# Activated rows of the expert stage transposed by transfers from SP's queue instead of by TensorE

## What was changed

`ga` is split in SBUF now: ScalarE writes the high f16 part `gah`, VectorE the low part `gal`. SP issues two transposing transfers per tile (128 x 512, f16) from SBUF to SBUF, into `gaTh` and `gaTl`, of which there are two each. TensorE's four transposes are gone, and the down product takes its eight products with the high part first and the four with the low part after a wait of their own. ScalarE's order is the high part of tile i+2, the output of tile i+1, the silu of tile i+3. SP's row loads and scale loads are placed behind the transfers, and the clearing transfers (`fill`) are interleaved with those of the first tiles.

```diff
-        EARLY_BUFFERS, LATE_BUFFERS = Carve(FREE_B), Carve(FREE_Z)
+        EARLY_BUFFERS, LATE_BUFFERS = Carve(FREE_B), Carve(-(-FREE_Z // 8) * 8)
         xin = [EARLY_BUFFERS((D,)) for _ in range(2)]
         meta = [EARLY_BUFFERS((XW - D,)) for _ in range(6)]
         xTh, xTl = ([EARLY_BUFFERS((DC, 128), f16) for _ in range(2)] for _ in range(2))
         gs = EARLY_BUFFERS((F,))
+        gaTh, gaTl = ([LATE_BUFFERS((FC, 128), f16) for _ in range(2)] for _ in range(2))
         ga = [LATE_BUFFERS((F,)) for _ in range(2)]
-        gaTh, gaTl = LATE_BUFFERS((FC, 128), f16), LATE_BUFFERS((FC, 128), f16)
+        gah, gal = LATE_BUFFERS((F,), f16), LATE_BUFFERS((F,), f16)
...
+            def turn(i, par):
+                if later(i, 1):
+                    sp.wait_ge(s["m_y_ps"], i - 1)
+                    sp.sem_inc(s["m_sent"], 1)
+                sp.wait_ge(s["m_gah"], i + 1)
+                sp.sem_inc(s["m_sent"], 1)
+                sp.dma_start_transpose(gaTh[par], gah).then_inc(s["m_aTh"], 16)
+                sp.wait_ge(s["m_gal"], i + 1)
+                sp.sem_inc(s["m_sent"], 1)
+                sp.dma_start_transpose(gaTl[par], gal).then_inc(s["m_aTl"], 16)
...
-            def m_load(i, k, use):
+            def m_rows(i, k, use):
 
                 r = sp.value_load(tile_in[0:1, ds(i, 1)], min_val=0, max_val=PADROW)
                 sp.wait_ge((s["m_xT_ps0"], s["m_xT_ps1"])[k % 2], use + 1)
                 sp.dma_start(xin[k % 2], x_rows[ds(r, 128), 0:D]).then_inc((s["m_x0"], s["m_x1"])[k % 2], 16)
+
+            def m_meta(i, k, use):
+
+                r = sp.value_load(tile_in[0:1, ds(i, 1)], min_val=0, max_val=PADROW)
                 sp.wait_ge((s["m_sc0"], s["m_sc1"])[k % 2], use * 16 - 16)
                 sp.dma_start(meta[k], x_rows[ds(r, 128), D:XW]).then_inc(s[f"m_meta{k}"], 16)
...
+            turn(0, 0)
...
+            fill(0, 1)
+            turn(1, 1)
+            fill(2, 3)
             load_rows(4, first * REGION + 512)
+            turn(2, 0)
             load_meta(4, 0, first * REGION + 512)
+            fill(4, 5)
+            load_rows(5, first * REGION + 640)
+            turn(3, 1)
+            load_meta(5, 1, first * REGION + 640)
             fill(6, 7)
-            load_rows(5, first * REGION + 640)
-            load_meta(5, 1, first * REGION + 640)
+            turn(4, 0)
             sp.wait_ge(s["m_fill"], 16 * (NE + 1))
             sp.wait_ge(s["b_scat"], 16 * 2 * QT * B)
             sp.wait_ge(s["m_maps"], 2)
 
-            for i in range(EARLY, 8):
-                m_load(i, i % 4, i // 2)
-            with sp.Fori(2, TILES // 4) as j:
+            m_rows(6, 2, 3)
+            m_meta(6, 2, 3)
+            m_rows(7, 3, 3)
+
+            def m_step(i, k, use, rows=True, meta=True):
+                turn(i, k % 2)
+                if rows:
+                    m_rows(i + 3, (k + 3) % 4, use + (k % 2 + 3) // 2)
+                if meta:
+                    m_meta(i + 2, (k + 2) % 4, use + 1)
+
+            for i in range(5, 8):
+                m_step(i, i % 4, i // 2)
+            with sp.Fori(2, TILES // 4 - 1) as j:
                 for k in range(4):
-                    m_load(4 * j + k, k, 2 * j + k // 2)
-            for i in range(TILES // 4 * 4, TILES):
-                m_load(i, i % 4, i // 2)
+                    m_step(4 * j + k, k, 2 * j + k // 2)
+            for i in range(TILES // 4 * 4 - 4, TILES):
+                m_step(i, i % 4, i // 2, i + 3 < TILES, i + 2 < TILES)
...
-            def m_transpose_a(i, par):
-                pe.wait_ge(s["m_a"], i + 1)
-                for c in range(FC):
-                    last = tr(bank(AT[c // 2], (2, 128))[:, c % 2], ga[par][:, 128 * c:128 * (c + 1)], ident)
-                last.then_inc(s["m_aT_ps"], 1)
-
-            def m_down(i, e):
-                pe.wait_ge(s["m_aT"], i + 1)
+            def m_down(i, par, e):
+                pe.wait_ge(s["m_aTh"], i * 16 + 16)
                 pe.wait_ge(s["m_y"], i + 1)
                 for c in range(FC):
-                    for n, (ap, wp) in enumerate(((gaTh, WDH), (gaTh, WDL), (gaTl, WDH))):
-                        last = mm(bank(Y, (D,)), ap[:, c], flat(wp[:, ds(e, 1), c, :]),
-                                  start=(c == 0 and n == 0), stop=(c == FC - 1 and n == 2))
+                    for n, wp in enumerate((WDH, WDL)):
+                        mm(bank(Y, (D,)), gaTh[par][:, c], flat(wp[:, ds(e, 1), c, :]), start=(c == 0 and n == 0), stop=False)
+                pe.wait_ge(s["m_aTl"], i * 16 + 16)
+                for c in range(FC):
+                    last = mm(bank(Y, (D,)), gaTl[par][:, c], flat(WDH[:, ds(e, 1), c, :]), start=False, stop=(c == FC - 1))
                 last.then_inc(s["m_y_ps"], 1)
...
-                if later(i):
-                    m_transpose_a(i - 1, 1 - par)
...
-            def m_copy_a(i):
-                act.wait_ge(s["m_aT_ps"], i + 1)
-                for n in range(2):
-                    A(gaTh[:, 2 * n:2 * n + 2], bank((7, 6)[n], (2, 128)), ACT.Copy).then_inc(s["m_aT_high"], 1)
+            def m_high(i, par):
+                act.wait_ge(s["m_a"], i + 1)
+                if later(i):
+                    act.wait_ge(s["m_aTh"], i * 16)
+                A(gah, ga[par], ACT.Copy).then_inc(s["m_gah"], 1)
...
+            m_high(1, 1)
             m_out(0, 0, 0, first)
+            m_silu(2, 2, 0)
 
             def m_four_steps(j, e=None):
                 for k in range(4):
                     i = 4 * j + k
-                    if not (isinstance(i, int) and i == 0):
-                        m_copy_a(i)
-                        m_silu(i + 1, (k + 1) % 4, j + (k + 1) // 4)
-                        m_out(i, k, j, e)
+                    m_high(i + 2, k % 2)
+                    m_out(i + 1, (k + 1) % 4, j + (k + 1) // 4, e if e is None or k < 3 else e)
+                    m_silu(i + 3, (k + 3) % 4, j + (k + 3) // 4)
...
-            def m_copy_a(i):
-                for n in range(2):
-                    dve.wait_ge(s["m_aT_high"], i * 2 + (n + 1))
-                    half = slice(2 * n, 2 * n + 2)
-                    last = V.tensor_tensor(gaTl[:, half], bank((7, 6)[n], (2, 128)), gaTh[:, half], ALU.subtract)
-                last.then_inc(s["m_aT"], 1)
+            def m_low(i, par):
+                dve.wait_ge(s["m_gah"], i + 1)
+                if later(i):
+                    dve.wait_ge(s["m_aTl"], i * 16)
+                V.tensor_tensor(gal, ga[par], gah, ALU.subtract).then_inc(s["m_gal"], 1)
...
-                    m_copy_a(i - 1)
+                    m_low(i - 1, (k - 1) % 2)
                     m_copy_x((k + 1) % 2, 2 * j + (k + 1) // 2 + 1, i + 1)
                     m_gate(i, k % 4, j + k // 4)
```

More of the change, by code:

```diff
@@ L326, in build @@
         b_lg_ps b_lmx b_lexp b_both b_cnt_ps b_dest b_scat b_h2_free
-        m_dve m_counts m_maps m_zero m_fill m_x0 m_x1 m_xT_ps0 m_xT_ps1 m_xT_high m_xT m_g_ps m_u_ps m_silu m_a m_aT_ps m_aT_high
-        m_aT m_y_ps m_y m_meta0 m_meta1 m_meta2 m_meta3 m_gate m_sc0 m_sc1
-        f_dve f_out f_st f_h0 f_h1 f_h2 f_h3 f_h4 f_h5 f_h6 f_h7"""
+        m_dve m_counts m_maps m_sent m_fill m_x0 m_x1 m_xT_ps0 m_xT_ps1 m_xT_high m_xT m_g_ps m_u_ps m_silu m_a m_aTl m_gah
+        m_aTh m_y_ps m_y m_meta0 m_meta1 m_meta2 m_meta3 m_gate m_sc0 m_sc1
+        m_gal f_out f_st f_h0 f_h1 f_h2 f_h3 f_h4 f_h5 f_h6 f_h7"""
         s = {n: sem(n) for n in names.split()}
@@ L526, in fill @@
                     sp.dma_start(x_rows[ds(n + e * REGION, 128), :], zer[:]).then_inc(s["m_fill"], 16)
-            sp.wait_ge(s["m_zero"], 1)
+            sp.wait_ge(s["m_counts"], 1)
             sp.dma_start(x_rows[PADROW:PADROW + 128, :], zer[:]).then_inc(s["m_fill"], 16)
-            sp.wait_ge(s["m_counts"], 1)
-            fill(0, 1, 2, 3, 4, 5)
+            sp.wait_ge(s["m_counts"], 2)
+            fill(0, 1)
+            turn(1, 1)
+            fill(2, 3)
             load_rows(4, first * REGION + 512)
+            turn(2, 0)
             load_meta(4, 0, first * REGION + 512)
+            fill(4, 5)
+            load_rows(5, first * REGION + 640)
+            turn(3, 1)
+            load_meta(5, 1, first * REGION + 640)
             fill(6, 7)
-            load_rows(5, first * REGION + 640)
-            load_meta(5, 1, first * REGION + 640)
+            turn(4, 0)
             sp.wait_ge(s["m_fill"], 16 * (NE + 1))
@@ L850, in c_count @@
                 mm(o[:, 2], onesb[0:T, 0:T], both[0:T, 1], start=False, stop=True).then_inc(s["b_cnt_ps"], 1)
-            G, U, XT, AT, Y = 1, 2, 5, (7, 6), 4
+            G, U, XT, Y = 1, 2, 5, 4
             def m_transpose_x(par, use, to=XT):
@@ L919, in m_early_x @@
                     m_transpose_x(i % 2, i // 2 + 1)
-            def m_early_a(c, i):
-                if final(c):
-                    m_transpose_a(i, i % 2)
             def step(m1, k0, k1, k2, k3):
@@ L947, in step @@
                 c_output(m1, 0)
-                m_early_a(m1, 0)
```

(33 more changed lines are left out.)

## What the kernel has to compute

```python
NE, F, TOPK = 8, 512, 2
logits = flat @ Wr
probs = softmax(logits)
topv, topi = top_k(probs, 2)
topv = topv / sum(topv)
w = sum(one_hot(topi, 8) * topv[..., None], axis=1)
g = einsum('td,edf->etf', flat, Wg)
u = einsum('td,edf->etf', flat, Wu)
a = silu(g) * u
o = einsum('etf,efd->etd', a, Wd)
out = clip(residual + einsum('te,etd->td', w, o), -100, 100)
```

## The kernel as it stood

| | us |
|---|---|
| Time (median of 3) | 1009.11 |
| Profiled execution: time, span | 1006.78, 1005.0 |
| TensorE busy (matmul) | 904.3 (90%) |
| TensorE weight load | 590.7 (59%) |
| VectorE busy | 695.5 (69%) |
| ScalarE busy | 528.0 (53%) |
| GpSimd busy | 332.4 (33%) |
| Granted TensorE clock, mean | 0.956 |

### One profiled run, no edit

The page is one execution under the profiler, slowest core; times in us unless marked ns, Lnnn a source line. Parts: engine busy times, 40 slices in busy tenths (PEclk is TensorE's granted clock), DMA queues, the critical chain, the costliest instruction groups (busy, mean ns, idle before and its releaser), DMA issues.

```text
span 1005.0 us, 22354 instructions
## 1 busy us (share of the span) xinstructions
PE 904.3 (90%) x6397; PEld 590.7 (59%) x6398; DVE 695.5 (69%) x1928; ACT 528.0 (53%) x1153; POOL 332.4 (33%) x519
## 2 busy tenths in 40 slices
PE   7999965799999999999999978789999999999950
PEld 2787843556666666666656644456666666666630
DVE  6789734789999999999989877645444444545426
ACT  3877713367767666666676755533333333333320
POOL 1000002225444445554444342443333434333330
PEclk7999977799999999999999989999999999999985
DMA  6322100001001111110100224243333343333339
GB/s 162 112 84 78 50 1 0 2 2 34 27 25 29 29 32 32 32 29 25 27 27 26 72 73 127 77 93 60 58 56 62 54 64 54 60 57 60 58 47 312
DMA packets 67928, 58.00 MB, mean 58 GB/s; under 512 B 25245, under 2 KB 59583, under 8 KB 67888
## 3 DMA queue, kind: packets, MB, share of 16 engines
q1 hardware_dynamic: 43016, 33.47, 12.6%
q0 software_dynamic: 18416, 17.96, 11.0%
q10 hardware_dynamic: 6456, 6.06, 1.8%
HBM read 29.70 MB, written 27.18 MB: 57 GB/s over the span
## 4 chain that ended last, share of the span: by engine, by line
PE 76%; DVE 8%; DMA 5%; ACT 4%; issue 3%; SPq 1%; POOL 1%; POOLq 0%; DVEq 0%; ACTq 0%
PE bank L869 16%; PE bank L885 8%; PE bank L608 7%; PE bank L648 4%; PE bank L756 4%; PE bank L721 3%; PE bank L794 3%; PE bank L752 3%; PE bank L778 3%; PE bank L877 3%; PE bank L781 3%; PE bank L819 3%; PE bank L674 2%; DMA h_rows<-pool 2%; PE bank L803 2%
## 5 line engine op out<-in xcount | busy, mean ns | idle before, releaser
L869 PE MATMUL bank<-WH,pool 128*128 x560 | 190.7, 381 | 2.9 <-DVE pool L1710 2.9
L1723 DVE TENSOR_TENSOR pool<-bank,pool 128x256 f16<-128x256 f32 x140 | 52.9, 419 | 163.2 <-ACT pool L1188 153.7
L1584 DVE TENSOR_REDUCE pool<-bank 125x4 f32<-125x500 f32 x192 | 125.1, 673 | 12.8 <-PE bank L756 6.5
L2017 POOL DMA_INDIRECT h_rows<-pool x70 | 108.8, 1554 | 23.6 <-issue 22.5
L1139 ACT ACTIVATE pool<-bank 125x500 f32<-125x500 f32 x192 | 106.6, 614 | 8.5 <-PE bank L781 8.2
L885 PE MATMUL bank<-pool 128*128 x840 | 104.9, 274 | 4.0 <-DVE pool L1723 3.1
L869 PE MATMUL bank<-WL,pool 128*128 x280 | 106.7, 381 | 0.0
L1199 ACT ACTIVATE pool<-bank,pool 128x256 f32<-128x256 f32 x70 | 33.3, 475 | 128.4 <-PE bank L885 128.4
L885 PEld LDWEIGHTS bank<-pool 128*128 128x128 f16 x840 | 75.8, 97 | 37.6 <-issue 25.2
L1892 POOL TENSOR_TENSOR pool<-pool,mhalf 125x2 f32<-125x2 f32 x32 | 27.7, 864 | 209.7 <-DVE pool L1467 209.7
L1887 POOL TENSOR_TENSOR gate_p<-mhalf 1x1 f32<-1x1 f32 x134 | 27.3, 204 | 195.7 <-DMA h_rows<-pool 131.6
(11 more groups left out here) (277 smaller groups left out, 2006.4 us busy)
## 6 DMA issues: line engine op xcount, KB each, us to landing
pool<-x_rows SPq DMA_DIRECT2D x70, 128.0 KB, 2.2
pool<-in_L_ffn_Wg SPq DMA_DIRECT2D x16, 256.0 KB, 2.7
pool<-in_L_ffn_Wu SPq DMA_DIRECT2D x16, 256.0 KB, 3.0
pool<-in_L_ffn_Wd SPq DMA_DIRECT2D x8, 512.0 KB, 5.2
h_rows<-pool SPq DMA_DIRECT2D x16, 250.0 KB
pool<-h_rows SPq DMA_DIRECT2D x8, 448.0 KB
out<-pool ACTq DMA_DIRECT2D x8, 448.0 KB
x_rows<-pool SPq DMA_DIRECT2D x9, 134.0 KB, 3.1
```

What stands on the lines that cost most here:

```text
L869: last = mm(bank((G, U)[which], (F,)), xp[:, c], flat(wp[:, ds(e, 1), c, F * which:F * (which + 1)]), start=(c == 0 and n == 0), stop=(c = ...
L1584: V.tensor_reduce(heads_, bank(RING[n % 2], (2, 2, T), parts=T), AX.X, ALU.max).then_inc(s["b_s_max"], 1)
L1723: last = V.tensor_tensor(gaTl[:, half], bank((7, 6)[n], (2, 128)), gaTh[:, half], ALU.subtract)
L2017: P.indirect_dma_start(out=h2_rows, out_offset=bass.IndirectOffsetOnAxis(ap=meta_of(i, k).bitcast(i32)[:, NE:NE + 1], axis=0), in_=yo[par] ...
```

## On the chip

Slower: a run takes 6.8% more time than it did.

The kernel takes 1077.88 us after the change (median; 1073.79 to 1079.16), 1009.14 us before. The ratio is 1.068, 95% interval 1.065 to 1.071: 68.7 us slower. The profiled execution has a span of 1072.0 us against 1005.0.

What follows compares the result with a forecast made beforehand. The prediction took TensorE to bound the expert stage: 1008 us, less 27 for transposes removed, plus 4 for late transfers, gives 985 us, range 975 to 1035.

Steps and rivals of the forecast that it cites:

- TensorE's share: Expert stage: TensorE bounds every step, 4.58 us between down products; removing four transposes, 0.44 us, leaves 4.14 us a tile.
- The 27 us that I counted: Expert stage: upper limit of the gain, 62 tiles times the 0.44 us taken off TensorE.
- The landing of the transposing transfer: Between high part and down product: assumed 2.8 us, somewhat slower than the nearest plain row's 2.2 us from issue.
- a deadline: Down product due 4.1 us after the up product; product, high part and transfer take 3.6 us, margin 0.5.
- the way to the other side: Transposing transfer takes 5 us, or two hold SP's queue beyond a tile: 5.1 us a tile, near 1040; slower 0.36.
- Lateness counting by half: Down product: a late tile holds up only every second step, so 0.05 to 0.1 us a tile, 4 us in all.
- the 62 tiles of my sum: Some 62 tiles between the expert stage's start and the last tiles, each gaining at most 0.44 us.
- The last tiles: Last four tiles gain nothing: the chain there runs through scatters of 3.7 to 3.9 us that wait for one another.

## Looking back

### Why the prediction was wrong

I predicted 985 us, a gain of 24; the kernel takes 1077.88 and was 1009.14 before, a loss of 68.7.

**The main cause: SP's list of work per tile became longer than TensorE's.** Issuing one transposing transfer of 128 x 512 f16 holds SP for about 1.2 us (medians of 1.23 for the high part and 1.19 for the low). Two of them (2.4), the row load and the scale load (0.35 each) and 0.84 and 0.87 us of address load and register steps ahead of these make 5.2 us in a short tile, with 0.4 of small steps around the transfers, and 5.5 in the mean, all of it one engine's work in order. From 760 to 1000 us SP waited for another engine for 0.4 us in all. The kernel ran at 5.54 us a tile, and at 4.63 before. Four runs show it. With one address load less in three of four tiles (0.46 us a tile by the timeline), the period fell by 0.47 us and the kernel took 1049.98 us. With the row loads moved to ScalarE's queue and both transposing transfers kept, it took 1033.27 us. With both transfers made plain, which issue in 0.48 us, it took 1009.45 us, and with those plain transfers and SP held by unused address loads, 1123.97 us. From tile 12 to tile 60 the longer period cost 43.4 of the 68.7 us; the rest is the start (18.9) and the last tiles (4.9).

**TensorE's share (4.58 us a tile, 0.44 of it removed, 4.14 left): right, but not the limit any more.** With plain transfers the shortest tiles took 4.12 us. The 27 us that I counted did not come even so: TensorE stood idle for about 0.7 and 0.3 us in two of four tiles, perhaps for the landing of the transfers, which is not shown, and that kernel ran at 4.51 us a tile on average, which brings 5.7 us from tile 12 to 60, and it was 8.8 us late at tile 12. It came out level with the kernel before.

**The landing of the transposing transfer (2.8 us assumed): right as a median, too short where it counts, and used in the wrong sum.** The page after the change has a median of 2.9 us from issue to landing, and in the chain it is mostly 3.3 to 3.4. I took this as the cost of the transfer and gave SP's queue no term of its own. That was the step that failed: I compared a latency with a deadline and did not add up the work of the engine that issues. The program could have warned me: before the change SP already issued two loads a tile with an address load. The only place where the queue came in was the way to the other side, with 1040 us: two transfers that hold SP's queue for longer than a tile. It pointed at the right engine, but not in these terms: the two transfers hold SP for 2.4 us, well under a tile, and only with the loads does the list reach 5.5. The time, 1077.88 us, lies beyond its 1040 as well.

By the Trainium skill, page Advanced Engine Details and Errata, section X-Bar Transpose (TRN2), transposing transfers "are as fast as regular DMAs". The traces here do not agree for a transfer of this size. The median to landing is 2.9 us, against 2.3 for the plain one in the kernel with SP held, where the DMA engines were less busy (0.40 of their time against 0.53). Issuing one takes 1.2 us against 0.48, and this second difference set the time.

**Lateness counting by half: fits roughly, but its size was missed.** I had put the down product's lateness at 0.05 to 0.1 us a tile, 4 us in all. With the rows on ScalarE's queue, SP waited 0.6 us a tile, and the way from the product over the transfer was the limit: the up product ended at 862.45 us, the down product began at 867.74, 5.29 us later, in place of the 4.14 of TensorE's own work. The mean of the two is 4.72, and 4.84 was measured. Half of the lateness is 0.58 us a tile, which over the 62 tiles of my sum would be 36 us in place of 4, an estimate. So behind the SP limit stood a second one, which alone ate up the gain: 4.84 us a tile against 4.63 before.

**The start: missed.** I gave the first tiles no loss. SP's list there also holds the clearing transfers and the row loads, in fixed order with the transfers of five tiles, and TensorE waited for the row load of tile 6 until 678.40 us, 5.35 us without work; then the granted clock was 0.50 until 682 us, and the up product took 2.57 us in place of 1.29. At tile 12 the kernel was 18.9 us late, and with plain transfers 8.8. With that one load put ahead of the transfers of tile 4, that tile was 1.9 us earlier, and the time, 1073.84 us, was not clearly different: SP's list took it back.

**The last tiles: a small miss.** From tile 60 on the kernel lost 4.9 us more where I had expected no gain and no loss.

**Not the DMA engines.** They are busier after the change (0.53 of their time against 0.38), but with the rows on ScalarE's queue they were at 0.65 and the kernel was 44.6 us faster than the changed one.

### What to carry to other kernels

When work moves from a busy engine to transfers, add up the issuing engine's own list per step: each issue, each address load with its register steps, in order, and compare the sum with the step's period. Take it over a whole pass of the loop and not over one tile: here the tiles went from 5.20 to 5.97 us. The time to landing says whether data come in time; only the time of issue says whether the queue keeps up. A load that a later tile needs can be held up behind a transfer that waits for the present tile's result; here, putting one such load ahead brought 1.9 us at that tile and nothing clear at the end.

### What the runs showed of the hardware

- Issuing a transposing transfer (128 x 512 f16, SBUF to SBUF) held SP for about 1.2 us (medians 1.23 and 1.19); the plain one of the same bytes 0.47 to 0.48, a load of 128 KB from DRAM 0.35.
- An address load between two loads on SP costs 0.6 us (the distance of the two is 1.15 to 1.22 us with it and 0.55 to 0.61 without it), of which the chain lists 0.43.
- The transposing transfers come with many small packets: 119,176 packets on SP's queue against 43,016, for 18.4 MB more, 241 bytes each for the 76,160 added. They did not set the time by keeping the DMA engines busy; whether the longer issue comes from them is not shown.
- A plain 128 KB transfer inside SBUF took 2.6 to 4.1 us to land (median 3.2, in the chain) in the kernel where ScalarE issued a 128 KB load right behind it, and 2.3 (median) in the kernel where SP was held.
- After 5.35 us without work TensorE's granted clock was 0.50 of the full one (1.2 GHz) from 678 to 682 us, and six matmuls took 2.57 us in place of 1.29.
